# Two one-hot products of a graph kernel cut into three pieces each, and the second one issued one batch later

## The chip, the cores and the metric

One Trainium2 chip, one of its cores. Five engines run their own instruction streams and meet at semaphores: TensorE (PE, matrix products), VectorE (DVE, elementwise), ScalarE (ACT), GpSimd (POOL, here almost only indirect DMAs) and SyncE (SP, DMAs). The metric is the device time of one execution in microseconds, as the median of several; the profile comes from one of the executions.

## The reference, cut to what matters

One layer of a graph network and one mixture-of-experts layer over 6250 nodes with 256 features, with 100000 edges:

```python
def _L0_gnn_ref(x, W, edge_row, edge_col, edge_val):
    h = jnp.einsum('nd,od->no', x, W)
    msgs = edge_val[:, None] * h[edge_col]
    out = jax.ops.segment_sum(msgs, edge_row, num_segments=N_NODES)
    return out

x = x + _L0_gnn_ref(_layernorm(x, axis=-1), L0_gnn_W, src, dst, edge_weight)
x = x + _L0_ffn_ref(_layernorm(x, axis=-1)[None], ...)[0]
```

`src` is the row that an edge adds to, `dst` the row that it reads. The second layer computes gate logits for 16 experts, takes the best 2 per node, and adds their outputs (256 to 512, relu, 512 to 256), weighted, to the node.

## The kernel before, in words

**Stages.** (1) Edges are brought into an order by window, which is a block of 128 target rows; (2) for each edge tile POOL gathers normalized rows of x by an indirect DMA, and PE sums them into windows; (3) experts. Stage 1 is the one that the change touches. It has 100352 edge places, 784 in each of 128 partitions, as 14 chunks of 56.

**Stage 1.** DVE and PE count how many edges of each chunk fall into each window (`mark`, `starts`), and DVE gives every edge a place in its chunk (`place`): a row (0 to 255, `row_b`) and a slot in it (0 to 31, `place_b`). `destinations` says where in DRAM each group of the chunk goes. Then a loop permutes the edges by matrix products with one-hot matrices. It takes 14 edges per partition at a time: 4 batches a chunk, `BATCHES` = 56. For one batch n:

- `hots(n)`, first instruction (L564): `rowhot[n % 3]`, 7 x 256 x 2 elements in bf16, is 1 where the row number is the edge's row. It waits until PE has ended batch n - 3 (`permuted`), whose buffer it takes.
- `hots(n)`, second instruction (L568): `colhot[n % 2]`, 7 x 32 x 2, the same for the slot. It waits until the fields of batch n - 2 are made (`fields_ready`).
- `fill(n)` (L577): `fields[n % 3]`, 7 x 6 x 32 x 2, is `colhot` times the edge's six values (code and weight, three bf16 pieces each, `pieces`). It waits for batch n - 3 on PE and for the colhot of the same batch (`colhot_ready`).
- PE (L718): 28 matmuls of 192 columns, rowhot as weights and fields as moving data, into two PSUM banks for each chunk. It waits for `rowhot_ready` and `fields_ready` of batch n and increments `permuted`. From batch 7 on, PE also turns one tile of x and multiplies another by the gate's weights (L696, L705), with ACT copying between them (L445).
- `take(c)` (L584): DVE sums the three pieces of a finished chunk out of PSUM into records, in the iteration of the third batch of the next chunk; the last chunk's is issued after the loop.
- POOL (`scatter(c)`, L376): four indirect DMAs write the chunk's records to DRAM (`edge_groups`).

After all scatters SP reads the records back (L337), ACT and PE turn them, DVE makes the edge tables (L645 to L650), and stage 2 begins with POOL's first gather (L804).

Everything is written out by hand: each engine executes its instructions in the order of the code, so the order on DVE in the loop is that of the calls at L628 to L635. The names in the profile: `work` is the one buffer that holds rowhot, colhot, fields and records; `low_i` holds `row_b` and `place_b`; `tables` holds `pieces`.

Of the kernel before, what the change touches and what calls it, by code (L numbers as in the profile page):

```python
# [36 lines left out]
def gnn_moe_kernel(nc, x, src, dst, edge_weight, gnn_w, gate_w, gate_b, w1, b1, w2, b2, gamma, beta, out):  # L37
    fp32, bf16, i32, u32, i16 = mybir.dt.float32, mybir.dt.bfloat16, mybir.dt.int32, mybir.dt.uint32, mybir.dt.int16
    ALU, ACT, AX = mybir.AluOpType, mybir.ActivationFunctionType, mybir.AxisListType
    ds = bass.ds  # L40

    P = 128
    N, D = x.shape
    NE = src.shape[0]
    EX, _, F = w1.shape
    EPS = 1e-5
    NB = D // P
# [16 lines left out]
    SP_ = 32  # L64
# [28 lines left out]
    with ctx:  # L93
# [6 lines left out]
        def sem(name):  # L100
            return ctx.enter_context(nc.semaphore(name))
# [55 lines left out]
        row_b, place_b = (low_i[:].bitcast(bf16)[:, h * COLS:(h + 1) * COLS].rearrange("p (c t) -> p c t", t=CT) for h in range(2))  # L157


        VALUES = 2 * PIECES  # L160
        HB = TB // 2
        assert 3 * (TT + GR) * 4 >= VALUES * COLS * 2
        pieces = tables[:].rearrange("p q e -> p (q e)")[:, 0:VALUES * COLS // 2].bitcast(bf16).rearrange("p (e v b) -> p e v b", v=VALUES, b=2)
# [32 lines left out]
        RP, RJ, RM = 3, 2, 3  # L196
        place_at = 0

        def again(*shape):
            nonlocal place_at  # L200
            size = math.prod(shape)
            place_at += size
            assert place_at <= work.shape[1]
            names = "abcd"[:len(shape)]
            return work[:, place_at - size:place_at].rearrange(f"p ({' '.join(names)}) -> p {' '.join(names)}", **dict(zip(names, shape)))

        rowhot = [again(HB, 2 * P).rearrange("p h r -> p (h r)").bitcast(bf16).rearrange("p (h r b) -> p h r b", h=HB, b=2) for q in range(RP)]
        colhot = [again(HB, SP_).rearrange("p h s -> p (h s)").bitcast(bf16).rearrange("p (h s b) -> p h s b", h=HB, b=2) for q in range(RJ)]
        fields_at = place_at
        fields = [again(HB * VALUES, SP_).rearrange("p h s -> p (h s)").bitcast(bf16).rearrange("p (h v s b) -> p h v s b", h=HB, v=VALUES, b=2) for q in range(RM)]  # L210
# [10 lines left out]
        iota_rows = again(1, 2 * P).rearrange("p o r -> p (o r)").bitcast(bf16).rearrange("p (r b) -> p r b", b=2)  # L221
# [53 lines left out]
        rowhot_ready = sem("rowhot_ready")  # L275
        colhot_ready = sem("colhot_ready")
        fields_ready = sem("fields_ready")
# [16 lines left out]
        BATCHES = NC * NBATCH  # L294
# [6 lines left out]
        with nc.Block() as block:  # L301
# [154 lines left out]
            def _(dve):  # L456
                link = Chain(dve, dve_own)
                v = nc.vector

                def factors(t):  # L460
                    these = slice(t * WB, (t + 1) * WB)
                    dve.wait_ge(std_ready, t + 1)
                    link(v.reciprocal(rstd[:, these], std[:, these]))
                    v.tensor_tensor(shift[:, these], minus_mean[:, these], rstd[:, these], ALU.mult).then_inc(shift_ready, 1)
# [61 lines left out]
                def destinations():  # L526
# [29 lines left out]
                    link(v.tensor_scalar(last_i[:], last_i[:], 2, None, ALU.arith_shift_right))  # L556
                    v.tensor_scalar(quad_i[:, 1:NW + 1], last_i[:], 2.0, 1.0, ALU.mult, ALU.add)

                def hots(n):
                    c, b = divmod(n, NBATCH)  # L560
                    ts = slice(b * TB, (b + 1) * TB)
                    if n >= RP:
                        dve.wait_ge(permuted, n - RP + 1)
                    v.tensor_tensor(rowhot[n % RP], iota_rows[:, None, :, :].to_broadcast([P, HB, 2 * P, 2]),  # L564
                                    row_b[:, c, ts].rearrange("p (h b) -> p h b", b=2)[:, :, None, :].to_broadcast([P, HB, 2 * P, 2]), ALU.is_equal).then_inc(rowhot_ready, 1)
                    if n >= RJ:
                        dve.wait_ge(fields_ready, n - RJ + 1)
                    v.tensor_tensor(colhot[n % RJ], iota_rows[:, None, 0:SP_, :].to_broadcast([P, HB, SP_, 2]),  # L568
                                    place_b[:, c, ts].rearrange("p (h b) -> p h b", b=2)[:, :, None, :].to_broadcast([P, HB, SP_, 2]), ALU.is_equal).then_inc(colhot_ready, 1)

                def fill(n):
                    c, b = divmod(n, NBATCH)
                    pairs = slice((c * CT + b * TB) // 2, (c * CT + b * TB + TB) // 2)
                    if n >= RM:
                        dve.wait_ge(permuted, n - RM + 1)
                    dve.wait_ge(colhot_ready, n + 1)
                    v.tensor_tensor(fields[n % RM], colhot[n % RJ][:, :, None, :, :].to_broadcast([P, HB, VALUES, SP_, 2]),  # L577
                                    pieces[:, pairs, :, None, :].to_broadcast([P, HB, VALUES, SP_, 2]),
                                    ALU.mult).then_inc(fields_ready, 1)

                def take(c):
                    dve.wait_ge(permuted, (c + 1) * NBATCH)
                    for h in range(2):
                        s = v.tensor_reduce(recs[:, c, h * KR:(h + 1) * KR, :, :].rearrange("p k f s -> p f k s"),  # L584
                                            sums_at[c % 2][h][:, 0:2 * PIECES * SP_].rearrange("p (q f k s) -> p f k s q", q=PIECES, f=2, k=KR), AX.X, ALU.add)
                    s.then_inc(recs_ready, 1)
# [38 lines left out]
                dve.wait_ge(pieces_set, 5)  # L625
                link(v.tensor_tensor(pieces[:, :, 5, :], by_two(wgt_e), pieces[:, :, 3, :], ALU.subtract))
                dve.wait_ge(rows_set, 2)
                for n in range(BATCHES):  # L628
                    hots(n)

                    fill(n)
                    if n in (2, 6):
                        factors(5 + n // 6)
                    if n % NBATCH == 2 and n > NBATCH:
                        take(n // NBATCH - 1)  # L635
# [580 lines left out]
        def nothing(*_):  # L1216
            pass
# [345 lines left out]
```

## Time and profile before

| | us |
|---|---|
| median of 3 runs (2066.59 to 2067.5) | 2067.33 |
| the profiled execution | 2066.59 |
| its span, first to last instruction | 2064.7 |
| DVE busy over the span | 977.3 (47%) |
| PE busy | 1468.7 (71%) |
| POOL busy | 1154.9 (56%) |

The shares are means over stages with different limits: the loop of the change takes some 229 us of the span, and it is read by itself below. Durations of single instructions are those of the recorded execution. In the timelines a row is a start in us from the span's beginning, a duration in us, the engine, the line, the operation, what is written and read, and, in brackets, how long the engine was idle before it and who released it.

### The profile page before, as it was taken

The numbers are of one execution on the slowest core, as the hardware profiler recorded it, in microseconds if no ns is written. First come the engines' busy times: TensorE is split into PE (matmuls) and PEld (weight loads), VectorE is DVE, ScalarE is ACT, GpSimd is POOL, SyncE is SP. The second block draws the span as 40 slices with busy tenths as digits, with TensorE's granted clock in tenths as the row PEclk, the third lists the DMA queues.
The fourth block names the chain that finished last, engine by engine and source line by source line (L and its number), as shares of the span: only waits on it lengthen the run. The fifth ranks groups of instructions, "written<-read, shape, count | busy, mean of one in ns | idle before, by whom it ended". The sixth has DMA issues, their size and how long they took to land. (4 is left out here: it accounts for less than half of the span.)

```text
span 2064.7 us, 33322 instructions
## 1 busy us (share of the span) xinstructions
PE 1468.7 (71%) x7822; PEld 1157.5 (56%) x7823; DVE 977.3 (47%) x2239; ACT 507.8 (25%) x1490; POOL 1154.9 (56%) x1156
## 2 busy tenths in 40 slices
PE   6006777467777777777777777777259999989954
PEld 4006777444554555455454545545149999988843
DVE  8999999533232333333333232333563333333347
ACT  4633101100100101010010100101534544434455
POOL 1002444377777777777777777777214554544425
PEclk9559999777788878888888888888679999999987
DMA  5102000033333333333333333333632222243366
GB/s 174 36 19 73 6 5 5 28 104 105 104 104 103 103 104 104 104 104 104 104 104 104 103 104 103 104 104 104 159 113 96 71 76 97 94 147 120 107 189 212
DMA packets 107296, 201.62 MB, mean 98 GB/s; under 512 B 19972, under 2 KB 68731, under 8 KB 107128
## 3 DMA queue, kind: packets, MB, share of 16 engines
q0 software_dynamic: 52672, 139.93, 22.9%
q1 hardware_dynamic: 43384, 46.50, 6.9%
q10 hardware_dynamic: 11200, 14.68, 2.1%
q8 instruction: 22, 0.36, 0.1%
q14 instruction: 18, 0.15, 0.0%
HBM read 165.17 MB, written 35.86 MB: 97 GB/s over the span
## 5 line engine op out<-in xcount | busy, mean ns | idle before, releaser
L804 POOL DMA_INDIRECT hbuf<-xn_rows,ix x832 | 797.4, 958 | 272.8 <-issue 232.5
L847 PE MATMUL bank<-hbuf,picks 128*128 x2032 | 654.8, 463 | 279.7 <-SPq L792 278.8
L847 PEld LDWEIGHTS bank<-hbuf,picks 128*128 128x128 f32 x2032 | 415.0, 222 | 498.4 <-issue 444.8
L830 DVE TENSOR_SCALAR picks<-iota_two,marks 128x256 f32<-128x256 f32 x832 | 334.5, 446 | 698.9 <-PE bank L847 684.5
L376 POOL DMA_INDIRECT edge_groups<-work,dest_i x56 | 92.8, 1656 | 290.9 <-DVE work L584 278.1
L718 PE MATMUL bank<-work 128*128 128x192 bf16 x1568 | 144.5, 248 | 140.3 <-DVE work L577 140.3
L913 ACT ACTIVATE agg<-bank 128x256 f32<-128x256 f32 x49 | 18.8, 383 | 869.1 <-PE bank L847 869.1
L1311 PEld LDWEIGHTS bank<-rowsT,w_sb 128*128 128x128 f32 x1744 | 212.2, 193 | 28.9 <-issue 24.2
L1311 PE MATMUL bank<-rowsT,w_sb 128*128 128x128 f32 x1744 | 215.6, 277 | 17.8 <-issue 17.8
L718 PEld LDWEIGHTS bank<-work 128*128 128x128 bf16 x1568 | 132.9, 97 | 145.4 <-issue 145.0
L1321 PE MATMUL bank<-w_sb,hT 128*128 128x256 f32 x872 | 207.8, 381 | 0.0
L1253 POOL DMA_INDIRECT expert_out<-y_sb,to_i x112 | 111.1, 992 | 169.7 <-DVE y_sb L1355 159.8
L1270 ACT ACTIVATE hT<-bank,b_cols 128x128 f32<-128x128 f32 x436 | 154.9, 367 | 148.5 <-PE bank L1311 138.1
L1239 POOL DMA_INDIRECT xt<-xn_rows,from_i x116 | 112.6, 970 | 112.4 <-DVE from_i L1333 58.1
L1321 PEld LDWEIGHTS bank<-w_sb,hT 128*128 128x128 f32 x872 | 158.1, 191 | 17.4
L1355 DVE TENSOR_TENSOR y_sb<-bank,b_b 128x256 f32 x109 | 46.3, 425 | 173.0 <-SPq L1234 143.9
L564 DVE TENSOR_TENSOR work<-work,low_i 128x3584 bf16<-128x3584 bf16 x56 | 113.0, 2019 | 0.0
L577 DVE TENSOR_TENSOR work<-work,tables 128x2688 bf16<-128x2688 bf16 x56 | 87.3, 1558 | 6.0 <-PE bank L718 0.5
L863 PE MATMUL bank<-wT,aggT 128*128 128x272 f32 x196 | 76.2, 528 | 0.0
L1330 DVE COPY rowsT<-bank 128x256 f32<-128x256 f32 x110 | 46.7, 425 | 54.8 <-PE bank L1295 53.5
L1265 ACT ACTIVATE rows<-xt 128x256 f32 x109 | 45.4, 416 | 84.4 <-PE bank L1311 52.9
L445 ACT ACTIVATE gw<-bank 128x256 f32<-128x256 f32 x49 | 18.8, 383 | 178.4 <-PE bank L696 170.3
(247 smaller groups left out, 1308.2 us busy)
## 6 DMA issues: line engine op xcount, KB each, us to landing
w_sb<-in_L_ffn_w_dram ACTq DMA_DIRECT2D x28, 512.0 KB, 4.9
hbuf<-xn_rows,ix POOLq DMA_INDIRECT x832, 2.8
xn_rows<-xn SPq DMA_DIRECT2D x11, 896.0 KB, 4.0
x<-in_x_dram SPq DMA_DIRECT2D x6, 896.0 KB, 10.9
ya<-expert_out SPq DMA_DIRECT2D x6, 896.0 KB, 5.6
yb<-expert_out SPq DMA_DIRECT2D x6, 896.0 KB, 7.8
out_dram<-o SPq DMA_DIRECT2D x7, 512.0 KB, 3.2
xn_rows<-x SPq DMA_DIRECT2D x3, 896.0 KB, 4.1
```

Of the source, the lines that this page charges most:

```text
L376: pool.indirect_dma_start(recs_dram, bass.IndirectOffsetOnAxis(ap=dest_i[:, k, c:c + 1], axis=0), recs[:, c, k, :, :].rearrange("p f s -> ...
L564: v.tensor_tensor(rowhot[n % RP], iota_rows[:, None, :, :].to_broadcast([P, HB, 2 * P, 2]), row_b[:, c, ts].rearrange("p (h b) -> p h b", ...
L577: v.tensor_tensor(fields[n % RM], colhot[n % RJ][:, :, None, :, :].to_broadcast([P, HB, VALUES, SP_, 2]), pieces[:, pairs, :, None, :].to_ ...
L718: s = nc.tensor.matmul(sums_at[c % 2][h][:, 0:2 * PIECES * SP_], rowhot[n % RP][:, k // 2, h * P:(h + 1) * P, k % 2], fields[n % RM][:, k ...
L804: pool.indirect_dma_start(hbuf[:, 1 + j, k, :], None, xn_dram, bass.IndirectOffsetOnAxis(ap=ix[:, 2 * j + k:2 * j + k + 1], axis=0)).then_ ...
L830: s = v.tensor_scalar(picks[:, j % 2, k, :], iota_two[:], marks[:, 0, 2 * j + k:2 * j + k + 1], marks[:, 1, 2 * j + k:2 * j + k + 1], ALU. ...
L847: m = nc.tensor.matmul(bk[q][:, 0:D], picks[:, j, k, q * P:(q + 1) * P], hbuf[:, ds(place + j, 1), k, :].rearrange("p s d -> p (s d)"), st ...
L1239: pool.indirect_dma_start(xt[:, k, :], None, xn2_dram, bass.IndirectOffsetOnAxis(ap=from_i[:, k:k + 1], axis=0)).then_inc(xt_in[k], 16)
L1253: pool.indirect_dma_start(y_dram, bass.IndirectOffsetOnAxis(ap=to_i[:, k:k + 1], axis=0), y_sb[:, k % 2, :], None).then_inc(y_sent[k], 16)
L1270: act.activation(hT[:, f, :], bk[f][:, 0:P], ACT.Relu, bias=b1_cols[:, ds(e * FB + f, 1)]).then_inc(hT_ready, 1)
L1311: m = nc.tensor.matmul(bk[f][:, 0:P], w1_sb[:, q, b, f * P:(f + 1) * P], rowsT[:, b, :], start=b == 0, stop=b == NB - 1)
L1321: m = nc.tensor.matmul(bk[5][:, 0:D], hT[:, f, :], w2_sb[:, q, f, :], start=f == 0, stop=f == FB - 1)
```

## The change

Three things. `rowhot` of a batch is written by three instructions instead of one, over 3, 2 and 2 of its 7 blocks (1536, 1024 and 1024 elements per partition), and the semaphore is incremented by the last of them. `fields` is cut in the same way (1152, 768, 768). And the loop runs one iteration more, with `fill` one batch behind `hots`. The waits within `hots` and `fill` are the same, and so are the buffers.

```diff
+                SHORT = [(0, 3), (3, 5), (5, HB)]
+
                 def hots(n):
...
-                    v.tensor_tensor(rowhot[n % RP], iota_rows[:, None, :, :].to_broadcast([P, HB, 2 * P, 2]),
-                                    row_b[:, c, ts].rearrange("p (h b) -> p h b", b=2)[:, :, None, :].to_broadcast([P, HB, 2 * P, 2]), ALU.is_equal).then_inc(rowhot_ready, 1)
+                    for h0, h1 in SHORT:
+                        s = v.tensor_tensor(rowhot[n % RP][:, h0:h1, :, :], iota_rows[:, None, :, :].to_broadcast([P, h1 - h0, 2 * P, 2]),
+                                            row_b[:, c, ts].rearrange("p (h b) -> p h b", b=2)[:, h0:h1, None, :].to_broadcast([P, h1 - h0, 2 * P, 2]), ALU.is_equal)
+                    s.then_inc(rowhot_ready, 1)
...
                     dve.wait_ge(colhot_ready, n + 1)
-                    v.tensor_tensor(fields[n % RM], colhot[n % RJ][:, :, None, :, :].to_broadcast([P, HB, VALUES, SP_, 2]),
-                                    pieces[:, pairs, :, None, :].to_broadcast([P, HB, VALUES, SP_, 2]),
-                                    ALU.mult).then_inc(fields_ready, 1)
+                    for h0, h1 in SHORT:
+                        s = v.tensor_tensor(fields[n % RM][:, h0:h1, :, :, :], colhot[n % RJ][:, h0:h1, None, :, :].to_broadcast([P, h1 - h0, VALUES, SP_, 2]),
+                                            pieces[:, pairs, :, None, :][:, h0:h1].to_broadcast([P, h1 - h0, VALUES, SP_, 2]), ALU.mult)
+                    s.then_inc(fields_ready, 1)
...
-                for n in range(BATCHES):
-                    hots(n)
-
-                    fill(n)
+                for n in range(BATCHES + 1):
+                    if n < BATCHES:
+                        hots(n)
+                    if n > 0:
+                        fill(n - 1)
```

DVE's instructions of two batches in the middle of the loop before. `low_i` as input marks rowhot (3584) and colhot (448), `tables` marks the fields (2688), and brackets hold the semaphores waited for:

```order
L564 TENSOR_TENSOR work<-work,low_i 128x3584 [waits permuted]
L568 TENSOR_TENSOR work<-work,low_i 128x448 [waits fields_ready]
L577 TENSOR_TENSOR work<-work,tables 128x2688 [waits colhot_ready,permuted]
L564 TENSOR_TENSOR work<-work,low_i 128x3584 [waits permuted]
L568 TENSOR_TENSOR work<-work,low_i 128x448 [waits fields_ready]
L577 TENSOR_TENSOR work<-work,tables 128x2688 [waits colhot_ready,permuted]
```

The same engine and place in the changed kernel, where the code has moved down some lines (L568 is rowhot, L573 colhot, L583 the fields):

```order
L568 TENSOR_TENSOR work<-work,low_i 128x1536 [waits permuted]
L568 TENSOR_TENSOR work<-work,low_i 128x1024 x2
L573 TENSOR_TENSOR work<-work,low_i 128x448 [waits fields_ready]
L583 TENSOR_TENSOR work<-work,tables 128x1152 [waits colhot_ready,permuted]
L583 TENSOR_TENSOR work<-work,tables 128x768 x2
```

Seven instructions stand where three stood, and the colhot that the fields name in their wait is now that of the batch before, with six long instructions and the next colhot in between. The end of the loop on DVE in the changed kernel, from the last colhot to the last take (L590):

```order
L573 TENSOR_TENSOR work<-work,low_i 128x448 [waits fields_ready]
L583 TENSOR_TENSOR work<-work,tables 128x1152 [waits colhot_ready,permuted]
L583 TENSOR_TENSOR work<-work,tables 128x768 x2
L583 TENSOR_TENSOR work<-work,tables 128x1152 [waits colhot_ready,permuted]
L583 TENSOR_TENSOR work<-work,tables 128x768 x2
L590 TENSOR_REDUCE work<-bank5 128x2x2x16 [waits permuted]
L590 TENSOR_REDUCE work<-bank3 128x2x2x16
```

The fields of the last two batches stand next to each other, with no rowhot between them. The streams of the other engines hold the same instructions in the same order.

## Rows read from the trace of the kernel before

**Rows 1.** The page: 40 slices of the span in tenths, and one costly group.
```profile
PE   6006777467777777777777777777259999989954
...
DVE  8999999533232333333333232333563333333347
...
L804 POOL DMA_INDIRECT hbuf<-xn_rows,ix x832 | 797.4, 958 | 272.8 <-issue 232.5
```
**Rows 2.** Windows: the loop, and its first batch: length, busy by engine, clock, DMA.
```profile
155.00:384.00 229.00, 171.58 (x1854) 166.66 (x1855) 220.26 (x199) 36.95 (x101) 88.16 (x52) 0.98 0.07 20
...
159.00:162.00 3.00, 2.70 (x18) 2.47 (x19) 2.96 (x4) 2.86 (x10) 0.00 (x0) 0.50 0.00 0
```
**Rows 3.** Waits in the loop: us in total, times, longest.
```profile
PE bank L718 <- DVE work L577: 140.3, 55, 87.2
...
DVE work L577 <- PE bank L718: 0.5, 1, 0.5
```
**Rows 4.** Groups by line and shape, DVE, first 400 us.
```profile
L564 DVE TENSOR_TENSOR work<-work,low_i 128x3584 bf16<-128x3584 bf16 x56 | 113.0, 2019 | 0.0
L577 DVE TENSOR_TENSOR work<-work,tables 128x2688 bf16<-128x2688 bf16 x56 | 87.3, 1558 | 6.0 <-PE bank L718 0.5
...
L568 DVE TENSOR_TENSOR work<-work,low_i 128x448 bf16<-128x448 bf16 x56 | 21.5, 384 | 0.0
...
L470 DVE TENSOR_TENSOR work<-win_b,iota_w 128x2744 bf16<-128x2744 bf16 x4 | 6.5, 1692 | 0.0
```
**Rows 5.** Timeline of one batch in the middle of the loop.
```profile
352.92 2.02 DVE L564 TENSOR_TENSOR work<-work,low_i 128x3584 bf16<-128x3584 bf16 x1
...
353.15 2.54 PE L718 MATMUL bank<-work 128*128 128x192 bf16 x28 [0.79 <-DVE work L577]
354.85 0.39 DVE L568 TENSOR_TENSOR work<-work,low_i 128x448 bf16<-128x448 bf16 x1
355.34 1.56 DVE L577 TENSOR_TENSOR work<-work,tables 128x2688 bf16<-128x2688 bf16 x1
...
355.74 0.52 PE L705 MATMUL bank<-gate_c,gw 128*128 128x16 f32 x4
...
356.82 2.02 DVE L564 TENSOR_TENSOR work<-work,low_i 128x3584 bf16<-128x3584 bf16 x1
```
**Rows 6.** Timeline of the first batch, DVE and PE.
```profile
157.18 0.38 DVE L568 TENSOR_TENSOR work<-work,low_i 128x448 bf16<-128x448 bf16 x1
157.59 1.56 DVE L577 TENSOR_TENSOR work<-work,tables 128x2688 bf16<-128x2688 bf16 x1
...
159.30 6.39 PE L718 MATMUL bank<-work 128*128 128x192 bf16 x56 [87.20 <-DVE work L577]
```
**Rows 7.** Timeline of `place`, DVE: dependent adds and a product behind them.
```profile
91.75 0.86 DVE L503 TENSOR_TENSOR cum<-cum,work 128x490 int16<-128x490 int16 x2
92.64 0.67 DVE L508 TENSOR_TENSOR work<-work,cum 128x980 int16<-128x980 bf16 x1
93.23 0.86 DVE L503 TENSOR_TENSOR cum<-cum,work 128x490 int16<-128x490 int16 x2
```
**Rows 8.** Timeline: scatters during the loop and after it.
```profile
345.12 2.02 DVE L564 TENSOR_TENSOR work<-work,low_i 128x3584 bf16<-128x3584 bf16 x1
...
348.28 1.66 POOL L376 DMA_INDIRECT edge_groups<-work,dest_i  x1 [0.30 <-issue]
...
349.02 2.02 DVE L564 TENSOR_TENSOR work<-work,low_i 128x3584 bf16<-128x3584 bf16 x1
...
389.31 0.97 POOL L376 DMA_INDIRECT edge_groups<-work,dest_i  x1 [0.30 <-issue]
```
**Rows 9.** Timeline of the loop's end and the first gather.
```profile
381.51 2.54 PE L718 MATMUL bank<-work 128*128 128x192 bf16 x28 [1.27 <-DVE work L577]
...
384.09 0.62 DVE L584 TENSOR_REDUCE work<-bank 128x64 f32<-128x192 f32 x2 [2.73 <-PE bank L718]
...
409.82 0.99 POOL L804 DMA_INDIRECT hbuf<-xn_rows,ix  x1 [19.54 <-DVE ix L813]
```

## The prediction

> **What bounds the kernel now.** I read the page's slices first [rows 1]: in slices 4 to 8 VectorE (DVE) is at 9 tenths and TensorE (PE) at 7. That is the permuting loop, 155 to 384 us, and the windows view gives DVE 220.26 of its 229 us against 171.58 for PE and 88.16 for POOL [rows 2]. The waits view says who waits for whom [rows 3]: PE waited for DVE's L577, the fields, 55 times, 140.3 us in all (87.2 of it once, before the first batch); DVE waited for PE once, 0.5 us. So DVE sets the loop's pace. Behind it stands a chain with nothing beside it: last batch, last take, scatter, reading back, tables, first gather at 409.82 [rows 9]. From there POOL sets the pace with 832 gathers, 797.4 us busy and 272.8 us between them [rows 1], which no step of the change touches. So a microsecond in the loop or at its tail is a microsecond of the total.
>
> Now one batch in the steady loop [rows 5]. DVE starts rowhot at 352.92, colhot at 354.85, the fields at 355.34, the next rowhot at 356.82: start to start 1.93, 0.49 and 1.48, a period of 3.90 us. At two elements per cycle of 0.96 GHz (what the durations say: 2019, 1558 and 384 ns for 3584, 2688 and 448 elements, 0.52 ns per element and some 152 to 158 constant [rows 4]) the elements alone take 1.867, 1.400 and 0.233. Taken off the start to start times, that leaves 63 ns after rowhot, 80 ns after the fields, but 257 ns after colhot: the fields read what colhot wrote and wait for its end. An instruction that doesn't wait starts about 85 ns before its predecessor's recorded end (2.02 against 1.93, 1.56 against 1.48).
>
> **The change, part by part.**
>
> *The wait that goes.* fill(n) becomes fill(n-1), so the fields no longer follow the colhot that they read; that one ended an iteration earlier. The start to start time after colhot should fall from 0.49 to 0.384 - 0.085 = 0.30. The first batches of before, which wait only for colhot, show 0.41 [rows 6]; from the fourth on a second wait, for the permuted batch, stands with it and 0.08 more is seen. I take both as hidden afterwards, since a wait that is already met costs nothing to see: rowhot waits for a permuted batch and still starts 80 ns of overhead behind the fields. That is 53 x 0.19 + 3 x 0.11 = 10.4 us gained. A check from elsewhere: two narrow adds where the second waits for the first take 0.86 for the pair of 0.411, hence 0.45 start to start, while the add behind L508, which waits for nothing just issued, starts 0.59 behind a 0.67 instruction [rows 7]: waiting costs about 0.12 each time. Bounds: nothing gained (if the gap isn't the wait's) up to 10.4.
>
> *The pieces that are added.* rowhot goes out in three instructions (1536, 1024, 1024 elements) and so do the fields (1152, 768, 768). The elements are the same; each batch has four more instructions. The price of one is what stands beyond its elements, start to start: 63 ns for rowhot's kind, 80 ns for the fields' kind [rows 5]. 56 x 2 x 0.063 = 7.1 us and 56 x 2 x 0.080 = 9.0 us, 16.1 together. Bounds: all at the lower row, 14.1. Upwards, the first window marks are the worst two-input bf16 row: 1692 ns for 2744 elements, 263 of them constant [rows 4], less 85 of overlap 178 ns; at that price the four cost 39.9 us. But their inner runs have four elements and a different pattern; rowhot, colhot and fields with inner pairs all show 151 to 158. I take 63 and 80.
>
> The Trainium skill speaks against the trade. "VectorE: DVE Perf Modes", The DRAIN you can't avoid and the rules for authors, says that a chain of copies took as long with a semaphore after each as with one after the last, and to minimize the count of operations and not of semaphores. By it the moved fill would give nothing and the sum would lack its 10.4. The trace agrees on the count (63 to 80 ns apiece) and not on the wait: 0.49 against 0.30, and 0.45 where no wait gives about 0.32 [rows 5, 7].
>
> *The tail.* Before, PE starts the last batch at 381.51, right behind the last fields, and take follows at 384.09 [rows 9]. Afterwards the last iteration issues fill(54) and fill(55) one behind the other, 1.64 us apart (1.40 + 3 x 0.08). PE starts batch 54 behind fill(54) and needs for a batch with its turn and gate work about 3.0: in rows 5 the 28 matmuls start at 353.15, the gate matmuls at 355.74 with 0.52 busy. So batch 55 starts about 3.0 behind batch 54, not 1.64: 1.35 us more between DVE's last fields and take (bounds 1.0, if the gate matmuls' recorded ends overlap the next batch, to 1.6). The scatter of group 12 is in front by then, as before.
>
> *The start.* The first batch now is released by fill(0), which ends at 155.23 + 2.35 + 4.0 = 161.7. PE comes from 87 us of idling and its granted clock is 0.50, the 1.2 GHz level, from 159 to 162, when the first batch starts at 159.30 [rows 2, 6]; that batch took up to 3.8 (56 matmuls in 6.39 us, less 2.54). Now it would end by 165.5, and rowhot(3), which reuses its buffer, comes at 165.9. No wait; 0.5 us once if the clock comes up later.
>
> *The distance to PE.* rowhot(n) waits for batch n-3. In the new order that batch was released one iteration earlier, and PE ends it about 2.7 us behind the release, with 4.0 to the rowhot: 1.2 us of room, where before there were about 5. colhot(n) waits for fill(n-2), issued in the iteration before. take(c) waits for a batch at least two iterations old. Cost 0; the cover is gone if PE's clock falls to 0.50 for a whole batch.
>
> *Sum.* The new period is 1.867 + 3 x 0.063, + 0.30, + 1.400 + 3 x 0.080 = 4.00 against 3.90. On the profiled execution (2066.59: span 2064.7 and 1.9 around it): + 16.1 - 10.4 + 1.35 = + 7.0 us, 2073.6. The median before is 0.74 above that execution, so the forecast is 2074.3.
>
> **The rivals.**
>
> *A, too small to tell (within 0.2%, about 4.1 us, which is what a measurement of this kernel can tell from no change).* All four pieces at 63 ns (14.1), the tail's 1.35 lost behind something: + 3.7, 2071.0. For it: 63 is the one row of the very same instruction kind. Against: the fields' own 80, and nothing lies beside the tail.
>
> *B, the wait gives nothing.* The gap behind colhot is the instruction's own, or the two waits' handling stays: + 16.1 + 1.35 = + 17.5, 2084.8. For it: colhot is the shortest instruction there. Against: 0.41 and 0.49 for the same instruction according to its waits.
>
> *C, faster.* A border between two pieces of one tile, with no wait between them, costs less than the borders that rows 5 show, which all have a wait instruction in them. It decides below 40 ns: four pieces x 56 x 0.040 = 9.0, as much as the wait's 10.4 less the tail's 1.35. At nothing: - 10.4 + 1.35 = - 9.0, 2058.3. Against: met waits look free in rows 5, and 0.59 for 980 elements (0.51) is 80 again [rows 7].
>
> *D, POOL between the pieces.* A scatter takes 1.66 us while DVE works and 0.97 when DVE is done [rows 8], so the two share something. More borders could let POOL in more often and hold DVE. If each of 52 scatters held it 0.97 once: + 50, near 2125. Against: the period with a scatter in it, 345.12 to 349.02, is 3.90 as well. The Trainium skill, "SBUF — State Buffer" (two separate sides), makes that sharing an exclusive lock taken by whichever starts first, for a whole instruction; by it a DVE piece would wait out a scatter that came first. The trace shows only POOL being lengthened.
>
> **How the numbers follow.** Forecast (+ 5 to + 10) 0.66; A 0.13; B, with partial forms from + 10 up, 0.12; C 0.06; D 0.03. Slower by over 0.2%: forecast, B and D, 0.81, less 0.02 for a forecast that lands low: 0.79. Same: A and that, 0.15. Faster 0.06. Range: 2069 (A with its 63 ns and somewhat less) to 2081 (a price of 100 ns per piece, 22.4 - 10.4 + 1.35 = + 13.4). That leaves out C, D and most of B, some 0.2.
>
> **What the new profile would show.** Rowhot's first piece would take 1536 elements at 0.52 plus 152, about 0.95 us, and the next start 0.86 behind it; the others 0.69 and 0.60. The fields: 0.76, 0.56, 0.56. Colhot to fields 0.30. The period 4.00, the loop 5.6 us longer up to DVE's last fields, then take 1.35 later against it. PE's idle time in front of a batch about 0.9. DVE's waits on PE stay near nothing, and the stretch from first gather to end keeps its length. It is wrong if the starts of two pieces lie under 40 ns beyond their elements (C), if colhot to fields stays above 0.4 (B), if pieces are longer when a scatter runs (D), or if DVE waits for permuted batches.

## The result and the profile after

The changed kernel takes 2114.51 us (median of 4, 2113.32 to 2117.22) against 2067.41 for the kernel before (4 runs, 2066.59 to 2070.35): a ratio of 1.0234, 95% interval 1.0223 to 1.0247. It is 47 us slower where 7 were forecast.

The page of the changed kernel, its busy tenths in 40 slices and the group of POOL's scatters (L376), with count, busy us, mean ns, idle us before and what ended the idling:

```profile
DVE  8999999322333332333333233333483333333347
...
POOL 1002999847777777777777777777404555544425
...
L376 POOL DMA_INDIRECT edge_groups<-work,dest_i x56 | 227.2, 4057 | 204.8 <-DVE work L590 188.3
```

DVE's row is hardly another than in [rows 1]. POOL's is: in slices 5 to 7, most of DVE's loop, it stands at 9 tenths, and at 8 in the next. Before, 52 scatters kept it busy for 88 of 229 us [rows 2]. The mean scatter now takes 4057 ns, where single ones took 1.66 us in the loop and 0.97 behind it [rows 8].

DVE does what the prediction said. One batch in the middle of the loop (start, duration, engine, line, what is written and read; x3 are the pieces):

```profile
339.76 2.21 DVE L568 TENSOR_TENSOR work<-work,low_i 128x1536 bf16<-128x1536 bf16 x3
...
341.83 0.44 DVE L573 TENSOR_TENSOR work<-work,low_i 128x448 bf16<-128x448 bf16 x1
342.13 1.74 DVE L583 TENSOR_TENSOR work<-work,tables 128x1152 bf16<-128x1152 bf16 x3
...
343.74 2.21 DVE L568 TENSOR_TENSOR work<-work,low_i 128x1536 bf16<-128x1536 bf16 x3
```

Start to start 2.07, 0.30 and 1.61: 3.98 us a batch against 3.90 in [rows 5] and the 4.00 forecast. The step from colhot to fields is the 0.30 that was worked out. The durations in these rows are a little longer than the start to start times plus the 0.085 of before (colhot 0.44 here, 0.384 before). They grow over the loop, from 0.39 at 159.75 to 0.45 at 383.22, while the start to start time stays 0.30. Waiting scatters alone don't explain it, as colhot still takes 0.39 at 214.22, when one had been waiting for 13 us; the reason is open.

POOL over the same program: the first two chunks with one take of DVE, the end of the backlog, and the way to stage 2 (L811 is the first gather; brackets: idle before, and releaser):

```profile
184.43 1.51 POOL L376 DMA_INDIRECT edge_groups<-work,dest_i  x1 [177.86 <-DVE work L590]
...
201.09 15.97 POOL L376 DMA_INDIRECT edge_groups<-work,dest_i  x1 [10.46 <-DVE work L590]
216.13 0.62 DVE L590 TENSOR_REDUCE work<-bank 128x64 f32<-128x192 f32 x2
217.36 16.15 POOL L376 DMA_INDIRECT edge_groups<-work,dest_i  x1 [0.30 <-issue]
...
381.91 5.81 POOL L376 DMA_INDIRECT edge_groups<-work,dest_i  x1 [0.30 <-issue]
388.02 0.97 POOL L376 DMA_INDIRECT edge_groups<-work,dest_i  x1 [0.30 <-issue]
...
437.60 0.97 POOL L376 DMA_INDIRECT edge_groups<-work,dest_i  x1 [0.30 <-issue]
458.46 0.98 POOL L811 DMA_INDIRECT hbuf<-xn_rows,ix  x1 [19.90 <-DVE ix L820]
```

The four scatters of the first chunk pass as before. The fifth starts at 201.09 and lasts until 217.06; from there each lasts 16.15 us, which with the 0.30 between two scatters is the time of one chunk on DVE. Each ends 0.9 us behind the start of take's reduction (216.13), the only other kind of DVE instruction in a chunk. A chunk makes four scatters and now only one gets through, so POOL falls behind. At 387.72, right behind DVE's last fields (they end at 386.88), it has done 16, and the other 40 follow at 1.27 us apiece, until 438.57. And DVE's end of the loop:

```profile
383.52 3.36 DVE L583 TENSOR_TENSOR work<-work,tables 128x1152 bf16<-128x1152 bf16 x6
391.02 0.62 DVE L590 TENSOR_REDUCE work<-bank 128x64 f32<-128x192 f32 x2 [4.13 <-PE bank L725]
```

The last take starts at 391.02 against 384.09 in [rows 9]: 6.9 us later, the forecast's 7.0. The last scatter ends 48.3 us later (438.57 against 389.31 + 0.97 = 390.28, [rows 8]) and the first gather starts 48.6 later (409.82 in [rows 9]). So 7 us of the loss are DVE's and PE's, 41 are POOL's backlog, and the rest of the program keeps its length but for some 2 us (the spans differ by 50.8: 2115.5 against 2064.7).

### The profile page after: what moved, and what is told of

Read it like the earlier page. It is cut to its first block and busy times, and to the rows that moved or that the text cites. A ratio compares the mean times of both kernels' runs of the same rounds, so it can differ in the third digit from the quotient of the medians.

```text
span 2115.5 us, 33546 instructions
## 1 busy us (share of the span) xinstructions
PE 1475.5 (70%) x7822; PEld 1162.0 (55%) x7823; DVE 987.9 (47%) x2463; ACT 508.7 (24%) x1490; POOL 1290.3 (61%) x1156
## 5 line engine op out<-in xcount | busy, mean ns | idle before, releaser
L811 POOL DMA_INDIRECT hbuf<-xn_rows,ix x832 | 798.3, 959 | 273.1 <-issue 239.8
L376 POOL DMA_INDIRECT edge_groups<-work,dest_i x56 | 227.2, 4057 | 204.8 <-DVE work L590 188.3
L568 DVE TENSOR_TENSOR work<-work,low_i 128x1536 bf16<-128x1536 bf16 x168 | 122.4, 805 | 0.9 <-PE bank L725 0.8
L583 DVE TENSOR_TENSOR work<-work,tables 128x1152 bf16<-128x1152 bf16 x168 | 96.3, 651 | 0.0
```

Of the source, the lines that this page charges most:

```text
L376: pool.indirect_dma_start(recs_dram, bass.IndirectOffsetOnAxis(ap=dest_i[:, k, c:c + 1], axis=0), recs[:, c, k, :, :].rearrange("p f s -> ...
L568: s = v.tensor_tensor(rowhot[n % RP][:, h0:h1, :, :], iota_rows[:, None, :, :].to_broadcast([P, h1 - h0, 2 * P, 2]), row_b[:, c, ts].rearr ...
L583: s = v.tensor_tensor(fields[n % RM][:, h0:h1, :, :, :], colhot[n % RJ][:, h0:h1, None, :, :].to_broadcast([P, h1 - h0, VALUES, SP_, 2]), ...
L811: pool.indirect_dma_start(hbuf[:, 1 + j, k, :], None, xn_dram, bass.IndirectOffsetOnAxis(ap=ix[:, 2 * j + k:2 * j + k + 1], axis=0)).then_ ...
```

## The experiments

The question was what keeps POOL out: the pieces or the moved fill, and by what. Each kernel below is the kernel before or the changed one with the edit shown. Ratios are against the kernel before, measured beside it on the same chip: 2068.51 us for the first four kernels, 2071.22 for the next four and 2069.58 for the last three. The ratios are estimated from the single runs and differ by up to 0.06% from the quotients of the medians.

**The pieces alone.** The loop of the kernel before, with the cut rowhot and fields.

```diff
-                for n in range(BATCHES + 1):
-                    if n < BATCHES:
-                        hots(n)
-                    if n > 0:
-                        fill(n - 1)
+                for n in range(BATCHES):
+                    hots(n)
+                    fill(n)
```

> Only the pieces; fill(n) stands behind hots(n) again, so the fields wait for the colhot just issued. In the changed kernel each scatter of POOL in the loop lasts 16.15 us, which is one chunk, against 1.66 before; 40 of them are left for the time after DVE's last batch. Theory H (hole): POOL gets in only where DVE stands empty for a moment, which the fields' wait gave it once per batch, and the moved fill took that away. Then scatters here stay at 1.6 to 2.0 us and the time is 2067.4 + 16 for four more instructions a batch = 2083 (2080 to 2086). Rival S (slicing): it is the pieces that keep POOL out. Then scatters last some 16 us here as well, and the time is 2067.4 + 16 + 40 to 48 = 2123 to 2131.

Measured 2086.24 us, ratio 1.0081 (1.0064 to 1.0098). Its scatters, and a colhot with its fields behind it:

```profile
L376 POOL DMA_INDIRECT edge_groups<-work,dest_i x56 | 60.5, 1080 | 339.4 <-DVE work L590 326.6
...
351.69 0.39 DVE L573 TENSOR_TENSOR work<-work,low_i 128x448 bf16<-128x448 bf16 x1
352.18 1.23 DVE L583 TENSOR_TENSOR work<-work,tables 128x1152 bf16<-128x1152 bf16 x2
...
426.46 0.99 POOL L810 DMA_INDIRECT hbuf<-xn_rows,ix  x1 [19.99 <-DVE ix L819]
```

The 0.49 from colhot to fields is back and the mean scatter takes 1.08 us, less than in the kernel before. So slicing shuts nobody out, and theory H holds; S is out. The time lies just above the 2080 to 2086 that were expected, and the scatters are shorter than the 1.6 to 2.0. The pieces alone cost 17.7 us by the medians, 16.8 by the ratio (13.2 to 20.3) and 16.6 at the first gather (426.46 against 409.82), where 16.1 were worked out.

The same trace shows that DVE is held by POOL too, now and then:

```profile
222.07 0.44 DVE L573 TENSOR_TENSOR work<-work,low_i 128x448 bf16<-128x448 bf16 x1
222.10 0.97 POOL L376 DMA_INDIRECT edge_groups<-work,dest_i  x1 [0.30 <-issue]
...
222.62 1.70 DVE L583 TENSOR_TENSOR work<-work,tables 128x1152 bf16<-128x1152 bf16 x3
```

A colhot with a scatter starting 0.02 to 0.03 us behind it takes 0.44 instead of 0.39, and the fields follow it by 0.55 instead of 0.49. That happens in 8 of the 56 batches, so it costs some 0.5 us in all.

**The shift alone.** The kernel before with the changed loop, rowhot and fields whole.

```diff
-                for n in range(BATCHES):
-                    hots(n)
-                    fill(n)
+                for n in range(BATCHES + 1):
+                    if n < BATCHES:
+                        hots(n)
+                    if n > 0:
+                        fill(n - 1)
```

> Only the shift: whole rowhot and whole fields, fill one batch behind. DVE's period should fall from 3.90 to 3.71 and its loop end 10 us earlier; take 1.35 later against it. Theory H: scatters last one chunk (about 15.3 us), 40 remain after the loop at 1.27 each; POOL ends near 424 instead of 390, and the time is 2067 + 34 = 2101 (2095 to 2107). Rival S: scatters stay below 2.1 us and the time is 2067.4 - 9 = 2058 (2057 to 2061).

Measured 2100.28 us, ratio 1.0152 (1.0135 to 1.0169). Two scatters of the second chunk and one batch on DVE:

```profile
198.34 14.87 POOL L376 DMA_INDIRECT edge_groups<-work,dest_i  x1 [8.18 <-DVE work L584]
213.52 15.05 POOL L376 DMA_INDIRECT edge_groups<-work,dest_i  x1 [0.30 <-issue]
...
343.03 2.05 DVE L564 TENSOR_TENSOR work<-work,low_i 128x3584 bf16<-128x3584 bf16 x1
344.97 0.42 DVE L568 TENSOR_TENSOR work<-work,low_i 128x448 bf16<-128x448 bf16 x1
345.27 1.58 DVE L577 TENSOR_TENSOR work<-work,tables 128x2688 bf16<-128x2688 bf16 x1
346.74 2.05 DVE L564 TENSOR_TENSOR work<-work,low_i 128x3584 bf16<-128x3584 bf16 x1
```

The period is the 3.71 that was expected, and POOL is shut out with whole instructions as well, for one chunk each time. The shift costs 32 us although it shortens DVE's loop.

**The changed kernel with a wait it doesn't need.** The moved fill waits for the colhot of the next batch too.

```diff
-                    dve.wait_ge(colhot_ready, n + 1)
+                    dve.wait_ge(colhot_ready, min(n + 2, BATCHES))
```

> The changed kernel, and the moved fill(n-1) also waits for the colhot of batch n, which it doesn't read: data and order as in the changed kernel, but DVE stands empty once per batch. Theory H: scatters 1.6 to 2.0 us, nothing left over, time 2067.4 + 16.1 + 1.35 = 2085 (2082 to 2088). Rival S, and a third (the two buffers' distance or the order of the batches keeps POOL out): scatters of 16 us and 2115 or more.

Measured 2087.17 us, ratio 1.0085 (1.0068 to 1.0102).

```profile
L376 POOL DMA_INDIRECT edge_groups<-work,dest_i x56 | 60.9, 1088 | 341.4 <-DVE work L590 328.6
...
350.84 0.38 DVE L573 TENSOR_TENSOR work<-work,low_i 128x448 bf16<-128x448 bf16 x1
351.33 1.70 DVE L583 TENSOR_TENSOR work<-work,tables 128x1152 bf16<-128x1152 bf16 x3
```

Same data, same order, one useless wait a batch, and the kernel is faster than the changed one by 27 us by the medians and some 31 by the ratios. The pause of some 0.1 us between the end of colhot (351.22) and the fields is all that POOL needs. Where fill reads its colhot from plays no part.

**The changed kernel with a memset.** One column of a dead tile, at the end of each batch; nothing waits for it.

```diff
                     if n > 0:
                         fill(n - 1)
+                    v.memset(gsum[:, n % NW:n % NW + 1], 0.0)
```

> The changed kernel with a memset of one column of a dead tile at the end of each batch, for which nothing waits. It reads no SBUF and leaves DVE no empty moment. Theory H in the narrow form (DVE must stand empty): scatters still 16 us, 2115 to 2118. Theory H in the wide form (POOL is kept out only while DVE's instructions with two SBUF inputs follow each other; any other kind between them lets it in, as take's reduction from PSUM did once per chunk): a scatter per batch, 4 us or less each, no backlog but one or two at the end, time 2067.4 + 7 + 57 x 0.02 to 0.1 = 2076 to 2082.

Measured 2076.25 us, ratio 1.0037 (1.0023 to 1.0051). POOL and DVE behind the take of one chunk:

```profile
216.71 0.97 POOL L376 DMA_INDIRECT edge_groups<-work,dest_i  x1 [11.59 <-DVE work L590]
...
219.26 1.13 POOL L376 DMA_INDIRECT edge_groups<-work,dest_i  x1 [0.30 <-issue]
...
219.96 0.06 DVE L639 MEMSET gsum<- 128x1 f32 x1
```

So far the wide form holds: DVE need not wait. The loss left, 7.7 us (4.8 to 10.5), agrees with the forecast's 7.0, in a kernel in which POOL isn't shut out.

**The shift with the memset, no pieces.** What the change could have been: the kernel before, the changed loop, the memset in it.

> Whole rowhot and fields, fill one batch behind, and the memset of one column at the end of each batch that let POOL in before. If the starved scatters were all that was wrong with the shift, what is left of it is the saved wait (0.19 x 53 + 0.11 x 3 = 10.4), the later take (1.35) and 57 memsets at 0.02 to 0.05 (1 to 3): 2068.0 - 10.4 + 1.35 + 2 = 2061 (2059 to 2063), with scatters under 2 us. If POOL needs the borders between the pieces as well (in the run with pieces and memset a scatter lasted 1.0 to 1.3, in the kernel before 1.6 to 2.0), one hole a batch passes one scatter: 3.7 us each, and the last chunk's come late by up to 5 us: 2066.

Measured 2062.43 us, ratio 0.9956 (0.9942 to 0.9969): faster than the kernel before. A batch on DVE, and the end of its loop:

```profile
338.44 0.39 DVE L568 TENSOR_TENSOR work<-work,low_i 128x448 bf16<-128x448 bf16 x1
338.75 1.56 DVE L577 TENSOR_TENSOR work<-work,tables 128x2688 bf16<-128x2688 bf16 x1
340.22 2.03 DVE L564 TENSOR_TENSOR work<-work,low_i 128x3584 bf16<-128x3584 bf16 x1
340.25 0.06 DVE L633 MEMSET gsum<- 128x1 f32 x1
342.16 0.39 DVE L568 TENSOR_TENSOR work<-work,low_i 128x448 bf16<-128x448 bf16 x1
...
376.83 0.62 DVE L584 TENSOR_REDUCE work<-bank 128x64 f32<-128x192 f32 x2 [4.25 <-PE bank L720]
...
402.79 0.98 POOL L806 DMA_INDIRECT hbuf<-xn_rows,ix  x1 [19.77 <-DVE ix L815]
```

The period is 3.72, so the memset costs at most 0.01 us; it is recorded beside the first instruction behind it. Scatters last 1.57 us in the mean. The 9.1 us gained (6.4 to 12.0) look like the 10.4 of the wait less the 1.35 of the tail, but the trace has other terms between them. DVE's last fields end 8.8 us earlier than in the kernel before (372.58 against 381.36): the 10.4, less some 0.6 for 57 memsets and 0.8 for longer waits for PE (1.3 us in two waits, against 0.5 in one). The tail takes 1.5 back (4.25 against 2.73 from the last fields to take), and the first gather starts 7.0 earlier (402.79 against 409.82).

**What counts as a break.** Two kernels like the one with the memset, with another short instruction in its place.

```diff
+                    v.tensor_tensor(gsum[:, n % NW:n % NW + 1], wsum[:, 0:1], wstart[:, 0:1], ALU.add)
```

> The changed kernel with an addition of two single columns in place of the memset, so with the same two SBUF inputs as the work around it. Theory K (kind: what keeps POOL out is an unbroken row of instructions with two SBUF inputs): scatters of 16 us, 2115 to 2120. Theory N (any short instruction breaks the row): scatters near 1 us, 2077 to 2082.

```diff
+                    v.tensor_copy(gsum[:, n % NW:n % NW + 1], wsum[:, 0:1])
```

> The changed kernel with a copy of one column, one SBUF input, in place of the memset. Theory K in the form that a second SBUF input is what holds POOL off: scatters near 1 us, 2077 to 2082. If any read of SBUF holds it off: scatters of 16 us, 2115 to 2120.

Measured 2080.64 (ratio 1.0042, 1.0027 to 1.0057) and 2081.55 (1.0050, 1.0031 to 1.0068). Times say that both break the row. The scatters say something that neither theory had. Of the kernel with the tiny tensor_tensor:

```profile
200.83 4.03 POOL L376 DMA_INDIRECT edge_groups<-work,dest_i  x1 [10.26 <-DVE work L590]
203.94 0.15 DVE L639 TENSOR_TENSOR gsum<-wsum,wstart 128x1 f32<-128x1 f32 x1
205.16 3.75 POOL L376 DMA_INDIRECT edge_groups<-work,dest_i  x1 [0.30 <-issue]
```

and of the kernel with the tiny copy:

```profile
205.88 3.74 POOL L376 DMA_INDIRECT edge_groups<-work,dest_i  x1 [0.30 <-issue]
```

One scatter passes per batch (the period is 4.05), where the memset let them pass at 1 us. Four a chunk is just what is needed, so next to nothing is left over. Theory K, that any unbroken row of instructions with two SBUF inputs holds POOL off, is refuted: a tensor_tensor of one column opens the way as a copy does, for one scatter. Nor does the number of SBUF inputs tell which breaks let one through and which more: the memset and take's reduction have none, and the reduction lets only one through.

**How long a break lasts.** The changed kernel with the memset in one batch of each chunk, `if n % NBATCH == 3`, `== 1` or `== 0` (the last two also with `n > 0`); take stands in the batch `== 2`.

> The changed kernel with the memset only in the fourth batch of each chunk, one batch after the take. If each break passes one scatter, two pass per chunk (the take's and the memset's), 8 us each, and about 26 of 56 are left at 1.27: 2074 + 33 = 2107. If a break opens POOL's way for some microseconds, all four pass within a batch or so after the memset and the time is 2075 to 2079.

> The changed kernel with one memset a chunk, in the batch before the one with the take: some 4 us ahead of the take and 5.4 us ahead of the first scatter. With the memset one batch behind the take the first scatter waited for it and the other three passed within 5 us of it, at 1.2 to 1.5 us. Theory T (a break opens the way for several microseconds, 7.8 at least as in the first chunk of the changed kernel): the first one to three scatters last 1.0 to 1.5, the last ones up to a chunk, so part of the backlog stays: 2080 to 2110. Theory R (take's reduction closes it again): only the scatter that is pending at a break passes, so one or two per chunk, 2105 to 2116.

> The same with the memset one batch earlier still, some 9.4 us ahead of the first scatter, which is the distance at which the second chunk's first scatter was shut out in the changed kernel. Theory T: shut, scatters of 16 us, 2112 to 2118. If the way stays open until something closes it other than time, as many scatters pass as in the run with the memset 5.4 us ahead.

Measured 2076.22 (ratio 1.0025, 1.0015 to 1.0035), 2075.06 (1.0032, 1.0022 to 1.0042) and 2074.45 (1.0023, 1.0012 to 1.0035). One memset a chunk is enough wherever it stands. For the first kernel the second expectation held (2075 to 2079). For the second the times of both theories were wrong. For the third theory T's was wrong (2112 to 2118), and the other, that something other than time closes the way, fits the time. With the memset one batch behind the take:

```profile
200.63 4.03 POOL L376 DMA_INDIRECT edge_groups<-work,dest_i  x1 [10.05 <-DVE work L590]
204.96 1.18 POOL L376 DMA_INDIRECT edge_groups<-work,dest_i  x1 [0.30 <-issue]
...
203.77 0.06 DVE L640 MEMSET gsum<- 128x1 f32 x1
```

With it in the batch before the take (the memset stands at 211.33):

```profile
200.22 11.99 POOL L376 DMA_INDIRECT edge_groups<-work,dest_i  x1 [10.06 <-DVE work L590]
212.52 1.17 POOL L376 DMA_INDIRECT edge_groups<-work,dest_i  x1 [0.31 <-issue]
...
221.90 1.19 POOL L376 DMA_INDIRECT edge_groups<-work,dest_i  x1 [0.31 <-issue]
233.15 11.99 POOL L376 DMA_INDIRECT edge_groups<-work,dest_i  x1 [10.06 <-DVE work L590]
```

With it one batch earlier still (at 207.28):

```profile
200.17 8.01 POOL L376 DMA_INDIRECT edge_groups<-work,dest_i  x1 [10.06 <-DVE work L590]
208.48 1.18 POOL L376 DMA_INDIRECT edge_groups<-work,dest_i  x1 [0.30 <-issue]
...
216.63 8.02 POOL L376 DMA_INDIRECT edge_groups<-work,dest_i  x1 [3.59 <-DVE work L590]
```

In each the pending scatter ends some 0.9 us behind the memset, and the ones behind it pass in 1 to 1.5 us. In the second kernel eight pass in a row, two chunks' worth, until 223.09, which is 11.8 us behind the memset and over take's reduction at 215.29. So neither time (theory T) nor the reduction (theory R) closes the way. In the third a scatter that starts 9.35 us behind the memset is shut out, and so is the one at 233.15 in the second: what they have in common is that POOL had stood idle before (3.59 and 10.06 us). That the way stays open as long as POOL keeps asking fits all three, and wasn't tested by itself. Idling alone isn't enough to close it: in the changed kernel POOL had been idle for 177.86 us when the first chunk's scatters passed.

**The best version.** The shift with the memset, the last two batches in the old order.

```diff
+                    if n == BATCHES - 1:
+                        fill(n - 1)
                     if n < BATCHES:
                         hots(n)
-                    if n > 0:
+                    if 0 < n != BATCHES - 1:
                         fill(n - 1)
```

> The shift with the memset, and for the last two batches the old order (the fields of batch 54 ahead of rowhot 55), so that PE has batch 54 behind it when the last fields come. The tail's 1.35 goes and one wait of 0.19 comes back: 1.2 us less than shift and memset alone, ratio 0.9950 (0.9935 to 0.9965); from DVE's last fields to take 2.7 us instead of 4.1. If the last take waits for something else, it stays at 4.1.

Measured 2059.01 us, ratio 0.9953 (0.9939 to 0.9966).

```profile
370.80 1.56 DVE L577 TENSOR_TENSOR work<-work,tables 128x2688 bf16<-128x2688 bf16 x1
...
375.24 0.62 DVE L584 TENSOR_REDUCE work<-bank 128x64 f32<-128x192 f32 x2 [2.87 <-PE bank L722]
```

The last take follows the last fields by 2.88 us instead of 4.25, which is the tail's 1.35 seen in the trace. The ratios of the two versions can't be told apart (0.9956 and 0.9953).

## Why the prediction was wrong, point by point

- *The wait that goes, 10.4.* Right: 0.49 became 0.30. The prediction names the 0.30 among what the trace shows, but it was worked out there; the changed kernel measured it. In the shift with the memset 8.8 us were left of it at DVE's last fields, after the memsets and the longer waits.
- *The pieces, 16.1.* Right in mechanism and size: 16.6 to 17.7 alone (ratio 1.0081).
- *The tail, 1.35.* Right: 4.14 us from the last fields to take in the changed kernel against 2.73 before, and 4.25 against 2.88 in the shift without and with the old order at the end.
- *The start.* The step put it at nothing, or 0.5 once if the clock came up later. The second case came: the granted clock from 162 to 166 us was 0.50, the 1.2 GHz level, where the kernel before had 0.94 in the same stretch, with PE busy from 161.90 on after 89.75 us of idling. DVE waited 0.53 us ahead of rowhot(3), so the 0.4 of room wasn't there.
- *The distance to PE.* Room enough but for one wait of 0.32 at 191.71, with a granted clock of 0.66 from 187 to 192 (1.00 before): the exception that the step named. All of DVE's waits for PE ahead of the last take come to 0.8 us against 0.5.
- *POOL.* This is the step that failed. It stands as half a sentence under the tail, "the scatter of group 12 is in front by then, as before", and it carried over scatters of 1.66 us into a DVE stream without the pause that they had lived on. The edit that was booked as pure gain, a wait taken away, cost 41 us on another engine, and by that on the path: the backlog of 40 scatters stands between the last take and the edge tables.
- *Rival D* had the shared resource, its price (+ 50) and the place (more time for scatters), and the wrong direction for most of it: it had POOL hold DVE, and argued itself down to 0.03 because DVE's period didn't change with a scatter in it. That hold exists, but it is 0.06 us in 8 batches of the pieces alone. The row that it quoted, 1.66 against 0.97 [rows 8], said that POOL is the one that waits; the question that it should have raised is where in DVE's stream those waits end. It also laid it on more borders, which the pieces alone refuted: with more borders, and the pause kept, scatters are shorter (1.08). The Trainium skill, "SBUF — State Buffer" (Who interferes with whom), says that the loser of the shared pair is fully blocked for the other's whole instruction. The trace agrees that POOL is blocked wholly, though no run here shows that it is this pair. It differs on the span: the block outlasts the instruction by far, 15.05 us where the longest DVE instruction beside it took 2.06.

The step on DVE's sum was right up to the last take, 6.9 against 7.0: DVE's last fields end 5.5 us later (386.88 against 381.36, forecast 5.6) and the tail adds 1.4. The changed kernel with a memset in each batch shows what that sum is worth when POOL isn't shut out, + 7.7.

## What to carry to other kernels

A wait on an engine's critical stream may be the pause in which another engine gets its turn at something shared. Before taking it away, look for an engine whose instructions are longer beside this stream than without it, and work out what its queue does when that turn never comes. If the wait is worth removing, put something harmless in its place: here one memset of one column a batch, at most 0.01 us each, kept the way open and turned 32 us lost into 9 gained.

## What the runs showed of the hardware that was not expected

- A row of DVE instructions that never pauses can shut a POOL indirect DMA out for as long as it lasts: 15.05 us in rows of whole instructions, 16.15 in rows of pieces, both ended by take's reduction.
- What ends it differs. A wait of DVE for its own result (some 0.1 us) or a one-column memset lets the pending scatter and those right behind it through at 1.0 to 2.0 us each. A reduction from PSUM, a tensor_tensor of one column or a copy of one column let one through, and the next waits for the next such break: 16.15 us, or 3.75 with one a batch. In every case the pending scatter ends 0.88 to 0.93 us behind the start of the memset, the reduction, the copy or the addition. Why the two groups differ is open.
- The first chunk's four scatters always passed, 1.06 to 1.51 us in the changed kernel. They came 1.5 us behind a wait of DVE for its own result (L463, L464), which fits, but POOL had been idle until then, so the condition at which the way closes again was seen only as "after POOL has stood idle" and isn't settled.
- A scatter that starts 0.02 to 0.03 us behind a colhot holds DVE for 0.06 us (0.55 instead of 0.49 to the fields, 8 times in the pieces alone); POOL's loss beside DVE is much the larger.
- A DVE instruction whose wait is met costs nothing to see, also with two waits: 0.30 from colhot to fields, as worked out.
